# A state-space layer, two feed-forward layers and attention on eight cores: warm-up products removed, token and weight loads split, boundary factors and the skip term moved to other engines

**Profile.** The page is one execution under the profiler, slowest core; times in us unless marked ns, Lnnn a source line. Parts: engine busy times, 40 slices in busy tenths (PEclk is TensorE's granted clock), DMA queues, the critical chain, the costliest instruction groups (busy, mean ns, idle before and its releaser), DMA issues.

```text
span 300.3 us, 5642 instructions; the slowest of 8 cores (294.2 to 300.3 us)
## 1 busy us (share of the span) xinstructions
PE 273.6 (91%) x1859; PEld 176.7 (59%) x1859; DVE 204.3 (68%) x677; ACT 176.7 (59%) x355; POOL 151.4 (50%) x220
## 2 busy tenths in 40 slices
PE   6899999999959798898968999999998999989994
PEld 4544334444415565666646788888445554668884
DVE  4299999999979699999693433005588778865200
ACT  2467877788853975666636545236566665644521
POOL 1376698899757798889688300000024443350000
PEclk9999999999996999999999999999999999999999
DMA  3992243336559764778990029100000000000000
GB/s 80 287 299 112 97 195 124 133 141 196 211 146 295 214 184 134 211 215 292 283 304 9 2 67 325 25 2 1 0 0 2 0 0 2 0 4 0 2 0 17
DMA packets 27125, 34.65 MB, mean 115 GB/s; under 512 B 2518, under 2 KB 22486, under 8 KB 25559
## 3 DMA queue, kind: packets, MB, share of 16 engines
q1 hardware_dynamic: 26824, 34.16, 35.8%
q10 hardware_dynamic: 272, 0.13, 0.1%
HBM read 25.68 MB, written 8.60 MB: 114 GB/s over the span
## 4 chain that ended last, share of the span: by engine, by line
PE 43%; DVE 26%; POOL 15%; issue 7%; ACT 5%; DMA 3%; DVEq 0%; POOLq 0%; SPq 0%; ACTq 0%
PE banks L1339 14%; DVE banks L419 8%; DVE banks L416 6%; POOL det L1132 5%; DVE ring L422 5%; PE banks L1553 4%; PE banks L1537 3%; POOL wide L1133 2%; POOL early L1133 2%; PE banks L1298 2%; PE banks L1527 2%; POOL early L1108 2%; POOL wide L1108 2%; PE banks L1500 2%; PE banks L266 2%
## 5 line engine op out<-in xcount | busy, mean ns | idle before, releaser
L266 PE MATMUL banks<-wide,valueT 128*128 128x512 f32 x128 | 59.4, 610 | 0.0
L1867 POOL TENSOR_SCALAR pr<-pr,rs,sg 128x512 f32<-128x512 f32 (+1 forms) x32 | 20.9, 663 | 72.3 <-DVE rs L1759 72.3
L1018 DVE TENSOR_TENSOR det<-banks,ring 128x1024 f32<-128x1024 f32 x32 | 38.3, 1219 | 9.3 <-DMA ring<-psi 5.1
L266 PEld LDWEIGHTS banks<-wide,valueT 128*128 128x128 f32 x128 | 24.4, 196 | 31.4 <-issue 30.9
L907 ACT COPY early<-banks 128x512 f32<-128x512 f32 x32 | 19.0, 594 | 29.2 <-PE banks L788 28.9
L419 DVE SCALAR_TENSOR_TENSOR banks<-ring,beta,banks 128x64 f32<-128x64 f32 x128 | 35.6, 278 | 0.0
L693 POOL TENSOR_TENSOR spare<-spare 128x512 f32<-128x512 f32 (+3 forms) x40 | 27.5, 687 | 8.0 <-ACT spare L290 5.6
L416 DVE TENSOR_TENSOR banks<-banks,bc 128x64 f32<-128x64 f32 x128 | 29.1, 227 | 1.6 <-DVE ring L422 0.8
L1339 PE MATMUL banks<-bc 128*128 128x256 f32 x128 | 28.6, 380 | 0.0
L1132 POOL TENSOR_TENSOR det<-det 128x256 f32<-128x256 f32 x32 | 23.4, 732 | 9.3 <-DVE det L1018 9.3
L422 DVE TENSOR_TENSOR ring<-ring,banks 128x64 f32<-128x64 f32 x128 | 27.4, 214 | 0.0
(11 more groups left out here) (244 smaller groups left out, 561.9 us busy)
## 6 DMA issues: line engine op xcount, KB each, us to landing
ring<-psi SPq DMA_DIRECT2D x15, 768.0 KB, 7.8
psi<-ring SPq DMA_DIRECT2D x7, 1024.0 KB, 4.0
wide<-in_w_bc SPq DMA_DIRECT2D x4, 1024.0 KB, 10.1
bc<-in_f_h SPq DMA_DIRECT2D x2, 1024.0 KB, 9.9
wide<-in_f_h SPq DMA_DIRECT2D x2, 1024.0 KB, 8.6
psi<-ring SPq DMA_DIRECT2D x2, 512.0 KB, 3.6
bc<-in_wkv SPq DMA_DIRECT2D x1, 1024.0 KB, 10.9
bc<-in_f_w SPq DMA_DIRECT2D x3, 256.0 KB, 6.1
```

What stands on the lines that cost most here:

```text
L266: mm = pe.matmul(k.bank[6 - g % 2 * 2 + u][:], m["valueT"][:, c, t * P:(t + 1) * P], w_bc[:, c, o:o + 4 * HN], start=(c == 0), stop=(c == 1))
L1018: dve.tensor_tensor(pp[:, q % 2].rearrange("p (i b k c n) -> p i b k c n", b=2, k=2, c=2, n=N), sc.unsqueeze(4).broadcast_to([P, G4, 2, 2, ...
L1867: pool.tensor_scalar(row, row, rs[:, g % 2, sl, h:h + 1], sg[:, sl, hd:hd + 1], ALU.mult, ALU.mult).then_inc(s["scaled"], 1)
```

**Starting point.**

| What | Value |
| --- | --- |
| Median of 3 runs | 302.69 us (301.24 to 303.55) |
| The profiled execution | 302.04 us, span of its slowest core 300.3 us |
| TensorE matmul busy | 273.6 us, 91% |
| VectorE busy | 204.3 us, 68% |
| ScalarE busy | 176.7 us, 59% |
| GpSimd busy | 151.4 us, 50% |
| Chain that ended last | PE 43%, DVE 26%, POOL 15%, issue 7%, ACT 5%, DMA 3% |

**Task.**

```python
proj = einsum('btd,od->bto', x, W_in)                 # gate 256, value 256, params 64
value = silu(causal_conv4(value_raw, dw_weight) + dw_bias)
dt = clip(softplus(params[..., 0] + dt_bias), 1e-4, 0.1)
kd = 0.5 * sigmoid(params[..., 1])
bc = einsum('bti,oi->bto', value, W_bc).reshape(B, T, 32, 4, 32)
bc = bc / (sqrt(sum(bc * bc, -1)) + 1e-8)
Bz, Bx, Cz, Cx = bc[..., 0, :], bc[..., 1, :], bc[..., 2, :], bc[..., 3, :]
def step(z, s):
    S = 1 / (1 + dt * kd + dt * dt * A)
    z = S * (z - dt * A * s + dt * Bz * u)
    s = s + dt * z + dt * Bx * u
    y = Cz . z + Cx . s
y = (y + skip * value) * silu(gate)
x = x + einsum('bti,oi->bto', y, W_out)
```

**Modification.** In the front, TensorE's seven discarded products are gone. The boundary factors `de` and `phi` are computed by GpSimd ahead of group 12 instead of by VectorE behind the recurrence. Before the last half block is stored, SyncE loads 16 further tokens of token load 0 and the first 112 of token load 1; behind that store the two need 16 tokens each. The skip term was added in the mix by 32 products of TensorE with `own`, a diagonal of `skip`; now ScalarE and GpSimd compute `svg = skip * value * gate` at groups 4 and 5, and the output projection adds `svg` times `W_out`. VectorE scales two units in one instruction of 1,024 elements. The feed-forward weights are loaded in four parts, for the first layer one behind each of the last four token loads. In attention, the query projection of pairs 3 to 7 stands ahead of `values` instead of behind `turn`.

```diff
...
 LINKS = TILES - 1
-EARLY = 6900
+EARLY = 6656
 SPARE = 3328
...
 LATE_SUMS = (3, 7, 10)
-WARM = (5, 2)
 TINY = 1e-37
...
             for q, n in LAST_PIECES if i == NBLK - 1 else ((0, STEPS),):
+                if q > 0:
+
+                    sp.wait_ge(stored[(NBLK - 2) % RINGX], 16 * len(range((NBLK - 2) % RINGX, NBLK - 1, RINGX)))
+                    load_tokens(sp, rec_ring(m), scratch["psi"], 0, SOONER, STEPS, loaded[slot_of(0)])
+                    load_tokens(sp, rec_ring(m), scratch["psi"], 1, 0, SOONER + STEPS, loaded[slot_of(1)])
                 sp.wait_ge(s["rec"], CHAIN * (STEPS * i + q + n))
...
         dve.tensor_reduce(m["ss"][:, SUMMED], sq[SUMMED].rearrange("p (a n) -> p a n", n=N), AX.X, ALU.add).then_inc(s["ss"], 1)
-        dve.wait_ge(s["de_loaded"], 16)
-        dve.wait_ge(s["abT_taken"], 3)
-        dve.tensor_scalar(de[:, 1], de[:, 0], feL[:, 0:1], None, ALU.mult).then_inc(s["de"], 1)
-        dve.wait_ge(s["de"], 1)
         dve.wait_ge(rec, CHAIN * P)
         dve.wait_ge(s["low"], P // SPAN)
-        for row in range(2):
-            dve.tensor_tensor(phi[:, row].rearrange("p (c n) -> p c n", n=N), entry(P - 1)[:, row],
-                              de[:, row].unsqueeze(1).broadcast_to([P, 2, N]), ALU.mult).then_inc(s["phi"], 1)
...
-        def keep_warm(calls):
-
-            for _ in range(calls):
-                pe.matmul(GATE[1][:, 0:P], k.ident[:], k.ident[:])
-
         def project_gate(c):
...
-        keep_warm(WARM[0])
         pe.wait_ge(s["row_loaded"], 16)
         pe.matmul(SPREAD[:], ones_le[0:1, :], dw_row).then_inc(s["dw_spread"], 1)
-        keep_warm(WARM[1])
         for t in range(TILES):
...
             det_exp(t, q)
+            if g in (4, 5):
+                act.wait_ge(s["skip_loaded"], 32)
+                act.mul(m["svg"][:, g - 4], m["valueT"][:, g - 4], skip[:, g - 4:g - 3])
             if g in BEHIND_EXP:
...
                 store_low(act, g + 4)
-            if g == 2 * TILES - 1:
-                act.wait_ge(s["skip_loaded"], 32)
-                for f in range(2):
-                    act.mul(m["own"][:, f], k.ident[:], skip[:, f:f + 1])
             if g in (9, 11):
...
+        def enter():
+
+            pool.wait_ge(s["de_loaded"], 16)
+            pool.wait_ge(s["abT_taken"], 3)
+            pool.tensor_scalar(de[:, 1], de[:, 0], feL[:, 0:1], 1.0, ALU.mult, ALU.mult).then_inc(s["de"], 1)
+            pool.wait_ge(s["de"], 1)
+            pool.wait_ge(s["rec"], CHAIN * P)
+            pool.wait_ge(s["low"], P // SPAN)
+            for row in range(2):
+                pool.tensor_tensor(phi[:, row].rearrange("p (c n) -> p c n", n=N), entry(P - 1)[:, row],
+                                   de[:, row].unsqueeze(1).broadcast_to([P, 2, N]), ALU.mult).then_inc(s["phi"], 1)
+
         for g in range(WEIGHED):
+            if g == SUMMED + 2:
+                enter()
             pool.wait_ge(s["sq"], g + 1)
...
             weigh(pool, m, g, s["weighed"])
+            if g in (4, 5):
+                f = g - 4
+                pool.tensor_tensor(m["svg"][:, f], m["svg"][:, f], m["gateT"][:, f], ALU.mult)
...
                 sp.wait_ge(s["prod"], 2 * (n - RL) + 2)
-            if n == 0:
-                load_tokens(sp, rec, scratch["psi"], n, SOONER, P - SOONER, loaded[slot_of(n)])
+            if n <= 1:
+                load_tokens(sp, rec, scratch["psi"], n, SOONER + STEPS, STEPS, loaded[slot_of(n)])
             else:
...
-            if n == PAIRS - 4:
+            if n >= PAIRS - 4:
                 sp.wait_ge(s["prod"], 2 * HG)
-                load_ffn(sp, ffn_weights(m, 0), ins, 0, k.ffn_loaded[0])
+                load_ffn(sp, ffn_weights(m, 0), ins, 0, k.ffn_loaded[0], n - (PAIRS - 4))
         sp.wait_ge(s["prod"], 3 * HG)
...
         sp.wait_ge(s["x"], TILES)
-        load_ffn(sp, ffn_weights(m, 1), ins, 1, k.ffn_loaded[1])
+        for part in range(4):
+            load_ffn(sp, ffn_weights(m, 1), ins, 1, k.ffn_loaded[1], part)
...
                                    start=False, stop=(j == 3))
-            if j == 1:
-                for i in range(4):
-                    row = slice(32 * i, 32 * i + 32)
-                    mm = pe.matmul(YG[f][row, 2 * N:2 * N + P], m["own"][:, f, row], m["valueT"][:, f, t * P:(t + 1) * P],
-                                   start=False, stop=False)
             mm.then_inc(s["yg"], 1)
...
             for f in range(2):
-                mm = pe.matmul(YG[1][:, projected:projected + P], yg[:, t % 2, f], m["w_out"][:, f], start=(f == 0), stop=(f == 1))
+                pe.matmul(YG[1][:, projected:projected + P], m["svg"][:, f, t * P:(t + 1) * P], m["w_out"][:, f], start=(f == 0), stop=False)
+            for f in range(2):
+                mm = pe.matmul(YG[1][:, projected:projected + P], yg[:, t % 2, f], m["w_out"][:, f], start=False, stop=(f == 1))
             mm.then_inc(s["out"], 1)
...
     def _(dve):
-        def scale(q):
-            g, u = divmod(q, 2)
+        def scale(g):
+
             dve.wait_ge(fs["rn"], 2 * (g // 4) + 2)
             dve.wait_ge(fs["weighed"], g + 1)
-            if q >= 2:
-                dve.wait_ge(s["prod"], q - 1)
-            own = rn[:, g // 4 % 2, g % 4, u * 4 * G4:(u + 1) * 4 * G4]
-            dve.tensor_tensor(SCALED[u][:].rearrange("p (a n) -> p a n", n=N), m["bc"][:, q].rearrange("p (a n) -> p a n", n=N),
-                              own.unsqueeze(2).broadcast_to([P, 4 * G4, N]), ALU.mult).then_inc(s["scaled"], 1)
+            if g >= 1:
+                dve.wait_ge(s["prod"], 2 * g)
+            own = rn[:, g // 4 % 2, g % 4]
+            dve.tensor_tensor(k.banks[:, 2:4].rearrange("p u (a n) -> p (u a) n", n=N),
+                              m["bc"][:, 2 * g:2 * g + 2].rearrange("p u (a n) -> p (u a) n", n=N),
+                              own.unsqueeze(2).broadcast_to([P, 8 * G4, N]), ALU.mult).then_inc(s["scaled"], 1)
...
             if q % 2 == 0:
-                dve.wait_ge(loaded[slot_of(n)], 16 * (n // RL + 1 + (n % RL == 0)))
-            dve.wait_ge(s["scaled"], q + 1)
+                dve.wait_ge(loaded[slot_of(n)], 16 * (n // RL + 1 + (2, 1, 0, 0)[n % RL]))
+            dve.wait_ge(s["scaled"], n + 1)
             if q == 0:
...
             if t >= 2:
-                dve.wait_ge(s["scaled"], HG * (t - 1))
+                dve.wait_ge(s["scaled"], HG // 2 * (t - 1))
             divisors(dve, m, rn[:, t % 2], t, fs["rn"], 2 * t)
...
         scale(0)
-        scale(1)
         sums(SUMMED + 1)
...
             if q % 2 == 1 and q + 1 < UNITS:
-                scale(q + 1)
-                scale(q + 2)
+                scale(q // 2 + 1)
         for n in range(done, 2 * TILES):
...
-def load_ffn(sp, w, ins, layer, loaded):
+def load_ffn(sp, w, ins, layer, loaded, part):
     f = {n: ins[f"f{layer}_{n}"] for n in ("w1", "w2", "h1", "h2", "w3", "s12", "s3")}
-    for j, n in enumerate(("w1", "w2")):
-        sp.dma_start(w["w12"][:, j], f[n]).then_inc(loaded, 16)
-    sp.dma_start(w["s12"], f["s12"]).then_inc(loaded, 16)
-    for j, n in enumerate(("h1", "h2")):
-        sp.dma_start(w["h12"][:, j], f[n].rearrange("(c p) o -> p c o", p=P)).then_inc(loaded, 16)
-    sp.dma_start(w["w3"], f["w3"].rearrange("(c p) o -> p c o", p=P)).then_inc(loaded, 16)
-    sp.dma_start(w["s3"], f["s3"].rearrange("(a d) -> a d", a=1).broadcast_to([P, D])).then_inc(loaded, 16)
+    if part == 0:
+        for j, n in enumerate(("w1", "w2")):
+            sp.dma_start(w["w12"][:, j], f[n]).then_inc(loaded, 16)
+        sp.dma_start(w["s12"], f["s12"]).then_inc(loaded, 16)
+    elif part < 3:
+        sp.dma_start(w["h12"][:, part - 1], f[("h1", "h2")[part - 1]].rearrange("(c p) o -> p c o", p=P)).then_inc(loaded, 16)
+    else:
+        sp.dma_start(w["w3"], f["w3"].rearrange("(c p) o -> p c o", p=P)).then_inc(loaded, 16)
+        sp.dma_start(w["s3"], f["s3"].rearrange("(a d) -> a d", a=1).broadcast_to([P, D])).then_inc(loaded, 16)
...
             scores(g, LONG)
+            if 2 <= g < PAIRS - 1:
+                project_q(g + 1)
             if g >= 2:
...
                 turn(g - 1, LONG)
-            if 2 <= g < PAIRS - 1:
-                project_q(g + 1)
             if g + 1 < PAIRS:
...
                 ("ss", [P, UNITS // 2, 2 * 4 * G4]), ("nr", [P, UNITS // 2, 2 * 4 * G4]),
-                ("ent", [P, 2, LINKS, P]), ("own", [P, 2, P]), ("w_out", [P, 2, D]),
+                ("ent", [P, 2, LINKS, P]), ("svg", [P, 2, T]), ("w_out", [P, 2, D]),
                 ("ring", [P, RINGX * STEPS * REC]), ("early", [P, EARLY]))})
```

**Predicted.** Four successive stages were taken to set the end: head, VectorE's recurrence, mix, then feed-forward and attention on TensorE. Gains of 1.0 + 0.8 + 2.3 + 0.3 + 1.7 = 6.1 us from 302.7 gave 296.6, stated as 297.0 us (293.8 to 300.2).

**Outcome.** Slower: a run takes 1.5% more time than it did.

The changed kernel takes 305.73 us (median of 4 runs, 304.76 to 308.62) against 302.36 us for the kernel before: ratio 1.0148, 95% interval 1.0109 to 1.0187. It is slower by 1.5%, where 1.9% faster was forecast. A ratio in this document is an estimate over the fast runs of both kernels, and not the quotient of the two medians, which is 1.011 here. In a later comparison on other hardware of the same kind the ratio was 1.0054 (1.0017 to 1.0091).

A forecast was written before the change was run, and what follows sets the result against it.

The forecast's parts named there:

- Handover: From the recurrence's end to the mix: a shorter last load, less the early load's sharing of queues, gains 0.8 us.
- a way to a slower kernel: First mix unit held up by GpSimd's added work and the early load, plus TensorE's colder head: 304 us; slower 0.04.
- Mix: Units passed between GpSimd and VectorE: splitting the feed-forward weights gains about 2.3 us, one long scaling perhaps 0.3 us.
- one long scaling for two short ones: VectorE in the mix: scaling two units in one instruction gains perhaps 0.3 us.
- Skip term: TensorE's skip products removed from the mix: mostly off the path, with no gain in the sum.
- Attention: Query projection moved ahead of the values fills TensorE's wait: about 0.35 us in each of five rounds, 1.7 us.
- Head: Before the recurrence: without TensorE's discarded products the transposes end up to 2 us sooner; 1.0 us counted.
- slower convolutions: In the head, TensorE may run its convolutions slower with less work behind it; the gain was counted as 1.0 us.

**Why the prediction was wrong.**

The forecast was 297.0 us, and the kernel took 305.7 us. The main cause is the early token load. 768 KB of loads were issued ahead of the last store of the recurrence, and the first product of the mix needs that store and a load behind it. The store took 7.8 us instead of 4.2 us, and the stretch from the end of the recurrence to the first product grew from 8.2 to 12.0 us. Put alone into the kernel before, these loads made it slower by 0.8% (ratio 1.0083, 1.0052 to 1.0115). Taken out of the changed kernel, they left it at 0.998 of the kernel before, and with only the 96 KB of load 0 early at 0.993, where the whole change stood at 1.005 and 1.015 in two other comparisons.

Handover: the failed step. It was forecast that the shorter last load gains and that the sharing of queues eats a part of it, 0.8 us gained in all. The order of issue was known from the diff, and the sum should have been made with it: 768 KB start about 1 us before the store. The last load shrank from 32 tokens to 16, but its time only from 4.33 to 4.00 us on the slowest cores. So there was little to win behind the store, and 3.6 us to lose in it. The Trainium skill, "DMA: Bandwidth & Descriptors", section "Queues, rings and completion order", says that on each DMA engine descriptors are consumed in ring order. The trace agrees: with 768 KB ahead of it from the same issuing engine all 128 packets of the store start in the second half of its 7.76 us, and in the first half only packets of the loads go; without the loads ahead the store took 4.19 us.

The wait had a second price that the forecast left out. TensorE had almost nothing to do for those microseconds (busy for 0.13 of 5 us on one core), and its granted clock then read 0.50 there, the lower of its two levels; it fell on all eight cores and not on four. The first eight units of the mix took 1.1 us longer.

The prediction had named a way to a slower kernel, and gave slower a chance of 0.04: the early load and GpSimd's added work hold up the first unit. The early load did. GpSimd's work did not: its last weighing ahead of its first combination ended at 85.2 us, where it had ended at 86.6 us before (medians), and the first product came only at 88.7 us.

Mix: one gain was right in mechanism, one had the wrong sign. The wait for the token load behind the feed-forward weights was real, 2.7 us, and it is gone; the last stretch of the mix is 1.7 us shorter, where 2.3 us were forecast. This too is read from the traces; no run undid the splitting. But one long scaling for two short ones, forecast at 0.3 us gained, costs 0.92 us over 16 units, on every core alike: 36.97 us, and 36.05 us with two scalings put back. VectorE is busy nearly all the time there (37.65 of 40 us from 110 to 150 us). Two short scalings cover each other's waits: the first needs the last product but one, and by the end of the second the first is ready. The long one has to wait for the product just ahead of it, and the product behind has to wait for it: gaps of 0.13 and 0.09 us, where the instructions overlapped by 0.09 us. All that the fusing saved is 0.05 us, 1.23 us for one scaling against 1.28 us for two. From the end of one product to the start of the next it takes 1.45 us instead of 1.11 us; a part comes back, as VectorE's wait for GpSimd falls from 0.62 to 0.27 us in a steady round of four units. The Trainium skill, "VectorE: DVE Perf Modes", section "Rules for kernel authors", says of chained operations not to fuse them for speed, and to minimize the number of operations and not semaphores. The trace agrees with the first half. With the second the measurement went the other way: half as many scalings with exposed waits took longer.

Skip term: forecast to lie mostly off the path, and put at nothing. The products taken out of the mix were off it: with the two scalings put back, units 8 to 24 took 36.05 us without these products, as they had with them in the kernel before. But the products put into the output projection are on it behind the mix: 0.44 us at 179.66 us on the chain, and the stretches around the feed-forward layer are 0.22 and 0.44 us longer. This is read from the traces alone; no run undid it.

Attention: right in mechanism, oversized. The query projection, moved ahead of the values, fills TensorE's idle time of 0.30 us, but it still takes TensorE's time: 0.63 us in the new place, where 0.43 us became free in the old. A round fell from 6.42 to 6.25 us, and attention by 0.6 us, not 1.7 us. Once TensorE has no rest in a round, what is moved within it gains nothing more.

Head: right in sign, and larger than forecast, 1.5 us instead of 1.0 us. The slower convolutions that were feared did not show: TensorE's granted clock was 1.00 over the first 20 us in both kernels. The recurrence kept its length, 60.5 us, so GpSimd's extra products and ScalarE's in the front cost nothing there.

With the early loads and the long scaling both undone the rest of the change is worth 1.5% (ratio 0.9846, 0.98 to 0.9892). That it is near the 1.9% forecast for all of it is in part luck: the head gave more than forecast, attention and the split weights less, and the skip term cost something.

**What to carry to other kernels.**

A load issued early is free only if nothing urgent is issued behind it before it is done: add its transfer time to the next store or load on the path, and keep it small or issue it behind. Two short instructions whose waits cover each other can beat one long instruction whose waits are exposed, so price the gaps at both ends before fusing. Work moved into an engine's rests shortens a stage at most by those rests.

**What the runs showed of the hardware.**

A store that the same engine issued 0.9 us behind 768 KB of loads waited for them: none of its 128 packets started in the first 3.9 us, and it took 7.76 us instead of 4.19 us.

With TensorE busy almost without a break, its granted clock was 1.00 from 65 to 85 us in the traces of the first comparison and 0.81 to 0.86 in all later ones, the changed kernel itself among them. With the early loads undone, the wait that ended last at the handover was then GpSimd's weighing, behind a projection of TensorE, and not the load. The ratio of the same two kernels was 1.0148 in the first comparison and 1.0054 in the later one; that the clock is the reason is likely, but not shown. That the kernel before met the same clock in those later comparisons is likely from its longer times, 304.9 and 306.3 us instead of 302.4 us, and from the trace of that kernel with the early loads added; by itself it was not traced there.
